# Zero matmuls in pairs 1 and 2, a smaller first lead of the input loads, and a gradual start of VectorE's sums, in an attention recommender head on 8 cores

**Profiler page.** One profiled execution on the slowest core, in us unless ns is written; L12 is line 12 of the kernel. 1 busy time (PEld: TensorE's weight loads), 2 busy tenths in 40 slices (PEclk: granted clock), 3 DMA queues, 4 the chain that ended last, 5 costly groups with the idle time before them and its releaser, 6 DMA issues.

```text
span 266.1 us, 10734 instructions; the slowest of 8 cores (240.7 to 266.1 us)
## 1 busy us (share of the span) xinstructions
PE 257.8 (97%) x3736; PEld 148.8 (56%) x3736; DVE 178.2 (67%) x665; ACT 148.5 (56%) x419; POOL 9.9 (4%) x10
## 2 busy tenths in 40 slices
PE   7999999999999999999999999999998999999985
PEld 2456555565565555565555656555654656666452
DVE  3756555264435858587685858687977887877872
ACT  2445656464656656366564646566665645645763
POOL 0000000000000000000000000000000040401300
PEclk9988888888888888888888888899999999999999
DMA  5998969789794978968786887888893456764000
GB/s 136 285 337 235 248 177 247 201 199 261 188 243 135 236 199 243 233 181 241 218 221 174 228 254 223 196 207 256 245 279 101 127 182 178 205 239 134 2 2 2
DMA packets 18565, 52.52 MB, mean 197 GB/s; under 512 B 2065, under 2 KB 2321, under 8 KB 18514
## 3 DMA queue, kind: packets, MB, share of 16 engines
q1 hardware_dynamic: 18514, 51.84, 70.6%
HBM read 51.83 MB, written 0.00 MB: 195 GB/s over the span
## 4 chain that ended last, share of the span: by engine, by line
PE 93%; issue 2%; ACT 2%; DMA 1%; DVE 1%; DVEq 0%; ACTq 0%
PE ps_y L532 39%; PE ps_x L511 37%; PE ps_z L561 9%; PE ps_z L605 1%; DMA pa<-att_params 1%; PE ps_x L582 1%; ACT h L395 1%; PE ps_z L646 1%; PE ps_y L605 1%; PE ps_x L684 1%; PE ps_y L490 0%; PE ps_x L532 0%; PE ps_y L689 0%; PE ps_y L655 0%; PE ps_z L582 0%
## 5 line engine op out<-in xcount | busy, mean ns | idle before, releaser
L395 ACT ACTIVATE h<-ps_x,c 128x200 f32<-128x200 f32 x256 | 93.7, 424 | 99.0 <-PE ps_x L511 95.7
L532 PE MATMUL ps_y<-h,pa 64*64 64x400 f32 x1016 | 129.1, 560 | 1.6 <-issue 1.1
L511 PE MATMUL ps_x<-xT,wu 64*64 64x200 f32 (+1 forms) x1528 | 127.0, 426 | 0.5 <-DVE h L791 0.5
L511 PEld LDWEIGHTS ps_x<-xT,wu 64*64 64x64 f32 x1528 | 72.3, 146 | 50.8 <-issue 47.1
L791 DVE TENSOR_TENSOR h<-ps_x,neg_c 128x400 f32<-128x400 f32 x128 | 72.3, 569 | 9.6 <-PE ps_x L511 9.5
L802 DVE TENSOR_TENSOR h<-ps_y,neg_g 128x400 f32<-128x400 f32 x63 | 36.2, 574 | 61.2 <-PE ps_y L532 61.2
L779 DVE SCALAR_TENSOR_TENSOR weighted<-chunk,att 128x200 f32<-128x200 f32 x192 | 60.1, 367 | 0.3 <-issue 0.3
L532 PEld LDWEIGHTS ps_y<-h,pa 64*64 64x64 f32 x1016 | 43.6, 141 | 29.7 <-issue 22.4
L407 ACT ACTIVATE h<-ps_y,g 128x200 f32<-128x200 f32 x128 | 47.8, 432 | 0.8 <-PE ps_y L532 0.8
L561 PE MATMUL ps_z<-h,w_slide 128*32 128x200 f32 (+1 forms) x768 | 27.2, 291 | 0.0
L561 PEld LDWEIGHTS ps_z<-h,w_slide 128*32 128x32 f32 x768 | 16.9, 114 | 16.8 <-issue 12.6
(11 more groups left out here) (100 smaller groups left out, 59.0 us busy)
## 6 DMA issues: line engine op xcount, KB each, us to landing
xT<-clicks_T SPq DMA_DIRECT2D x63, 400.0 KB, 4.9
chunk<-clicks_d SPq DMA_DIRECT2D x48, 400.0 KB, 5.6
x_pe<-clicks_t SPq DMA_DIRECT2D x12, 400.0 KB, 5.3
xT<-clicks_T SPq DMA_DIRECT2D x2, 200.0 KB, 4.5
pd<-din_params SPq DMA_DIRECT2D x1, 362.5 KB, 9.1
pa<-att_params SPq DMA_DIRECT2D x1, 268.0 KB, 3.5
newsT<-news_q SPq DMA_DIRECT2D x1, 256.0 KB, 5.6
catT<-news_n SPq DMA_DIRECT2D x1, 128.0 KB, 9.0
```

The lines of the kernel that those rows point to most:

```text
L395: ins = act.activation(h1[:, n % H1_RING, at:at + T], x_bank(n, 1)[:, e * T:(e + 1) * T], ACT.Relu, bias=c[:, 2 * n + e:2 * n + e + 1])
L511: mm = pe.matmul(x_bank(n, h)[f, cols], wu[lanes, f], xT[lanes, u % X_RING, at + cols.start:at + cols.stop], start=True, stop=True)
L532: mm = pe.matmul(y_bank(j, i)[at:at + F2, 0:TOK], w2[rows, :], h1[rows, (2 * j + i) % H1_RING, h * TOK:(h + 1) * TOK], start=(step == 0), ...
```

**Starting point.**

| what | before |
|---|---|
| time, median of 3 runs | 269.92 us (269.59 to 282.2) |
| the profiled execution: its own time | 268.03 us |
| the profiled execution: span of its slowest core (core 4) | 266.1 us |
| PE busy in that span | 257.8 us (97%) |
| DVE busy / ACT busy | 178.2 us (67%) / 148.5 us (56%) |
| HBM read over the span | 51.83 MB, 195 GB/s |
| chain that ended last: PE's share | 93% (L532 39%, L511 37%, L561 9%) |

**Computes.**

```python
# user_click (4096, 200, 64), news (4096, 64), all float32
emb = concatenate([user_click, news - user_click, news], axis=-1)       # 192 wide
h  = bn(emb, ...)
h  = relu(einsum('btf,fh->bth', h, att_W1) + att_b1)                     # 128
h  = relu(einsum('bth,hk->btk', h, att_W2) + att_b2)                     # 64
ai = sigmoid(einsum('btk,ko->bto', h, att_W3) + att_b3)                  # 1
user = sum(ai * user_click, axis=1)                                      # (4096, 64)
x = bn(concatenate([user, news], axis=-1), ...)
x = leaky(x @ din_W1 + din_b1); x = leaky(x @ din_W2 + din_b2)
y = sigmoid(x @ f_W + f_b)
```

**Patch.** Three things. PE issues six matmuls over a tile of zeros (128x128 weights, 256 columns, float32, into a PSUM bank that nobody has in use), three in pair 1 and three in pair 2, each ahead of one of PE's steps, behind a memset of that tile by VectorE. SyncE asks at the start for units 0 to 3 instead of 0 to 7, and pairs 2, 4, 6 and 8 release two units instead of one; the first loads of `x_pe` go from pairs 3 to 8 to pairs 1, 3, 5, 7, 50 and 52. VectorE's sums of the first block go 1, 2, 3, 4, 4, then 5 in six pairs and 4 in five, in place of 4 in each of 16 pairs.

```diff
     STEPS_A_PAIR = (4, 4, 5)
+    STEPS_FIRST = (1, 2, 3, 4, 4, 5, 5, 5, 5, 5, 5, 4, 4, 4, 4, 4)
+    assert sum(STEPS_FIRST) == D
     ...
         for d in range(D):
             sums_at[m].append((s, d))
-            if d % STEPS_A_PAIR[s] == STEPS_A_PAIR[s] - 1 or d == D - 1:
+            if s == 0:
+                m += len(sums_at[m]) == STEPS_FIRST[m - third_ends[0] - 1]
+            elif d % STEPS_A_PAIR[s] == STEPS_A_PAIR[s] - 1 or d == D - 1:
                 m += 1
 
+    X_FIRST = 4
+    units_at = [[] for _ in range(NP)]
+    u = X_FIRST
+    for m in range(NP):
+        for _ in range(2 if m in (2, 4, 6, 8) else 1):
+            if u < UNITS:
+                units_at[m].append(u)
+                u += 1
     PE_PIECES = 4
-    PE_LOADS_AT = (*range(3, 9), *range(56, 62))
+    PE_LOADS_AT = (1, 3, 5, 7, 50, 52, *range(56, 62))
     ...
+    SOFT_PAIRS, SOFT_COLS = 2, 256
     ...
+        still = sb("still", [P, BANK])
     ...
-            for u in range(1, X_RING):
+            for u in range(1, X_FIRST):
                 load_unit(u)
     ...
             for m in range(NP - 1):
                 sp.wait_ge(l1_done, UNIT * (m + 1))
-                if m + X_RING < UNITS:
-                    load_unit(m + X_RING)
+                for u in units_at[m]:
+                    load_unit(u)
     ...
+            def rest(m):
+                if 0 < m <= SOFT_PAIRS:
+                    pe.matmul(ps_z[:, 0:SOFT_COLS], still[:, 0:P], still[:, 0:SOFT_COLS], start=True, stop=True)
+
+            pe.wait_ge(still_done, 1)
             for m in range(NP):
                 j = m - L2_LAG
+                rest(m)
                 ...
                     second(j, 0)
                 if m > 0:
                     first(2 * m, (0,))
+                rest(m)
                 if j >= 0:
                     second(j, 1)
+                rest(m)
                 if m > 0:
                     first(2 * m, (1,))
     ...
             dve.memset(w3_slide[:], 0.0).then_inc(zeros_done, 1)
+            dve.memset(still[:], 0.0).then_inc(still_done, 1)
             dve.memset(g[:], 0.0).then_inc(zeros_done, 1)
```

More of the change, by code:

```diff
@@ L127, in attention_head @@
             sums_at[m].append((s, d))
-            if d % STEPS_A_PAIR[s] == STEPS_A_PAIR[s] - 1 or d == D - 1:
+            if s == 0:
+                m += len(sums_at[m]) == STEPS_FIRST[m - third_ends[0] - 1]
+            elif d % STEPS_A_PAIR[s] == STEPS_A_PAIR[s] - 1 or d == D - 1:
                 m += 1
+    X_FIRST = 4
[6 more added lines that the diff above has]
+                u += 1
+    assert u == UNITS and all(v <= m + X_RING for m in range(NP) for v in units_at[m])
     PE_PIECES = 4
-    PE_LOADS_AT = (*range(3, 9), *range(56, 62))
+    PE_LOADS_AT = (1, 3, 5, 7, 50, 52, *range(56, 62))
     pe_load_at = {m: (n // PE_PIECES, n % PE_PIECES) for n, m in enumerate(PE_LOADS_AT)}
@@ L237, in attention_head @@
         c_mm, c_done, neg_c_done = sem("c_mm"), sem("c_done"), sem("neg_c_done")
+        still_done = sem("still_done")
         g_mm, g_done, din_ready = sem("g_mm"), sem("g_done"), sem("din_ready")
```

**Effect.** New time over old: 0.9331, so faster.

| | before | after |
|---|---|---|
| median | 269.75 us (267.59 to 282.2, 4 runs) | 251.62 us (249.86 to 252.81, 4 runs) |
| ratio after to before | | 0.9331, 95% interval 0.9285 to 0.9377 |
| the profiled execution | 268.03 us | 249.86 us |
| span of its slowest core | 266.1 us | 248.3 us |

A forecast was written before the change was run, and what follows sets the result against it. PE was taken to bound the kernel, busy 97% of the slowest core's span, with its clock separating cores. 269.9 - 21.2 + 1.2 = 249.9 us, or 248.0 from the profiled execution's 268.0; it said 249, range 246 to 270.

The forecast's parts named there:

- the 21.2 us: Slowest core's span: if neither clock fall comes, core 4's 266.1 us becomes like core 7's 244.9 us, 21.2 us less.
- the two places of the falls: PE's restart about 14.3 us into core 4 and VectorE's first sums near 80.7 us in core 0; the change acts there.
- 1 to 1.5 us on the end: Zero matmuls on PE: 2.6 us for six, a good part taken up by waits, leaving this cost.
- 1.2: The forecast sum's term in us for the zero matmuls' cost on the end, put at 1 to 1.5 us.
- 269.9: The starting time in us of the forecast sum, before the 21.2 us comes off.
- the smaller lead costs nothing: Later input loads: no cost, as four units are in at the start and each is asked for four pairs ahead.
- The rival: Only the first fall goes, throttled cores fall near 80 us: 267 us, no difference by 2%; chance within 2% 0.36.
- The slower side: Both falls stay or reach more cores, a second following the first's end: about 276 us; chance of over 2% slower 0.11.

**Why the prediction was right, and where it missed.**

**What the time is made of.** The prediction said that the cores differ by their clock and not by their work, and that the gain would be the 21.2 us between a core that fell and one that did not. This held. It shows within one kernel: on a chip where the kernel before fell in 5 of 13 executions, it took 266.7 to 271.64 us with a fall and 248.44 to 251.03 us without. In the profile of the kernel before, core 4 fell to a granted clock of 0.81 (of 2.4 GHz, so between the two levels of 1.2 and 2.4 GHz) at 14.3 us for about 160 us, core 0 near 80.4 us for as long, and they took 266.1 and 263.7 us; after, all cores have a mean of 0.986 or more and the slowest takes 248.3 us. The slowest core's span is 17.8 us shorter, which fits the 21.2 us less the 3.4 us that the zero matmuls cost PE at the start (below). The main cause of 269.75 to 251.62 us is that no core's clock fell for long. The Trainium skill, "TensorE: Matmul & The Clock Gate", Part 1, tells of a peak-current limiter that takes a whole die to 13/16 of its clock, 81.2%, once three of its cores run dense matmuls, and holds it while the load lasts. The level of 0.81 agrees. The extent does not in the first trace, where two cores of a die fell and two stayed at 1.00. On another chip cores 4 to 7 all fell, but in two of four profiles one pair did so some 2 and 4 us after the other. Nor does the holding agree, as the clock came back after 160 us with PE still busy 4.00 us in 4.

**What does it.** The prediction took the two places of the falls, PE's start behind its first wait at full DMA and VectorE's first sums, for the cause, and the change for their cure. That the places decide is not shown, and the trace of the kernel before speaks against it. On all eight cores PE started again behind the same wait of 0.51 us, between 13.5 and 16.2 us, and only cores 4 and 5 fell there. Core 3 did so with as many GB/s as core 4 (368) and stayed at 1.00, as it did near 80 us with the sums running (PE's first instruction behind the wait, and two stretches):

```profile
13.99 0.57 PE L511 MATMUL ps_x<-xT,wu 64*64 64x200 f32 x8 [0.51 <-DVE h L791]
14.00:15.00 1.00, 1.00 (x16) 0.72 (x20) 0.22 (x1) 0.00 (x0) 0.00 (x0) 1.00 0.95 368
80.00:84.00 4.00, 4.00 (x76) 2.11 (x68) 3.32 (x15) 2.28 (x7) 0.00 (x0) 1.00 0.95 270
```

Nor had core 0's clock simply held until 80 us: it was at 0.53 and 0.62 in the stretches of 2 us from 8 and 10 us, went back to 1.00 by 12 us, and fell to 0.81 only later. What is shown is the whole change: on a chip where the kernel before fell in 11 of 11 executions, the changed one fell in 3 of 6, and in the first comparison in none of 4 against 4 of 4. Which part does it is open. The kernels with one part taken back ran on chips that cannot tell: on one, four cores fell in all 27 of their executions as in all 7 of the kernel before; on another, where the kernel before fell in 5 of 13, the changed kernel fell in 2 of 5 and the one without zero matmuls in 2 of 11. There is one sign for the zeros, one profile to a kernel: with real data in the same six matmuls core 4 fell at 17.0 us and without the six at 18.3 us, with zeros at 23.2 us in both kernels that had them. The Trainium skill, in the same Part 1 of "TensorE: Matmul & The Clock Gate", says that all-zero operands don't trip the limiter, and this delay agrees with that.

**The step that was mis-sized.** The prediction put the six matmuls at 0.43 us each, 2.6 us on PE, and 1 to 1.5 us on the end, since waits would take up a good part. Each keeps PE for 0.63 us, or 0.53 where two follow each other, 3.6 us for six, and PE reaches the end of layer 1 of pair 3 3.4 us later than without them; the wait that went was worth 0.55 us. On a chip where neither fell, the changed kernel took 2.3% longer than the kernel before (254.31 to 255.33 against 248.44 to 251.03 us), and without the zero matmuls the same time as the kernel before (ratio 0.997, 0.993 to 1.001). With 3.4 in place of 1.2 the sum would have been 269.9 - 21.2 + 3.4 = 252.1 us, where 251.62 were measured and 249 predicted. Why kernels with and without the zero matmuls lie 6.3 us apart on that chip, and not 3.4, stays open. The 0.43 us was the length of one record, and such a float32 matmul stands as two. So did the one it was read from, at 10.79 us in core 4 of the kernel before; its second record is

```profile
11.05 0.38 PE L591 MATMUL ps_y<-neg_c,pa 128*64 128x256 f32 x1
```

**The loads.** That the smaller lead costs nothing was not refuted: with the old lead the changed kernel took 1.0211 of the kernel before and with the new one 1.0231, well inside their intervals. So the loads are not what makes it 2.3% longer.

**The rival.** That only the first fall goes and the cores fall near 80 us, for 267 us, did not happen in the first comparison. The slower side, two falls in one execution for 276 us, did not either, but a later chip shows that something like it is real: 2 of 6 executions of the changed kernel took 285.11 and 286.24 us, with two cores at a mean clock of 0.81. What the prediction left out is that the same kernel falls in 5 of 13 executions on one chip and in 11 of 11 on another. A single trace could not tell it; the forecast of 249 us was for a chip that falls and an execution that doesn't. That all four executions of the first comparison were clear is in part luck: with the later chip's share of 3 in 6, four in four would come about once in sixteen.

**What to carry to other kernels.**

When cores with the same work differ by 20 us, look at each core's granted clock before any wait: here the whole gain of 6.7% was in it. An experiment on such a fall needs the changed kernel and the kernel before on the same chip, and counts of executions beside medians, since four kernels on a chip that always fell did not tell which part of the change matters. A remedy that costs PE time is paid everywhere (2.3% here) and pays back only on chips and in executions that would have fallen.

**What the runs showed of the hardware.**

- The clock fell to 0.81 in pairs of cores: 0 and 1, and 4 and 5, in the first trace, each pair within a microsecond. By the mean clocks of their executions, two other chips have it in pairs too (0 and 1, 2 and 3, 4 and 5, 6 and 7). On a further chip all four cores of die 1 fell, in two of four profiles one pair some 2 and 4 us before the other. In the first trace each fall lasted about 160 us although PE stayed busy throughout: 14.3 to 174.3 us in core 4, and 80.4 to 239.4 us in core 0. On the chip where all of die 1 fell the clock came and went instead: in one profile core 4 had 0.81, 0.96 and 0.84 in the stretches of 8 us from 40, 48 and 56 us. In one execution of a chip with pairs (282.16 us) all four cores of die 1 had a mean of 0.81 to 0.82.
- How often a core falls differs between chips: 5 of 13, 7 of 7 and 11 of 11 executions with a fall for the same kernel.
- A wait of 0.51 us behind full DMA does not decide it: all eight cores had it, two fell there.
- A fall of this length costs a core of this kernel about 18 to 25 us: 263.1 to 266.1 us against 240.7 to 244.9 us in the same execution.
- A float32 matmul of 128x128 weights over 256 columns stands as two records of 422 ns and keeps PE for 0.63 us, or 1.06 us for two in a row.
